# Cross attention: the 64-row products of a step in one block, values last, scores lagging by four steps

## The diff under test

Within a step the order SCORES, first UNIT, VALUES, second UNIT, side work, third UNIT becomes first UNIT, SCORES, other UNITs, side work, VALUES. Scores run 17 instead of 16 steps behind the unit products of the same tile number (`LAG` 3 to 4), which also extends the warm-up window by a step. SHIFT lies one step later, DEN and OUT one step later counted from the group's last scores (two steps on the common clock), and ScalarE takes `acc` one step later. Counts, shapes and buffers are the same.

```diff
-LAG = 3
+LAG = 4
 RING = 3
 WARM = KT + LAG + 1
@@
-        add(KT * (gr + 1) + 1, "SHIFT", gr)
-        add(after_scores(gr, 3), "DEN", gr)
+        add(KT * (gr + 1) + 2, "SHIFT", gr)
+        add(after_scores(gr, 4), "DEN", gr)
         if gr % 4 == 3:
-            add(after_scores(gr, 5), "OUT", gr // 4)
+            add(after_scores(gr, 6), "OUT", gr // 4)
@@
-            return scores + units[0:1] + values + units[1:2] + side.get(step, []) + units[2:]
+            return units[0:1] + scores + units[1:] + side.get(step, []) + values
@@
                 for step in range(first, last):
-                    v = score_step(step - 2)
+                    v = score_step(step - 3)
                     if v >= 0 and v % KT == KT - 1:
                         gr = v // KT
                         act.wait_ge(pv_mm, v + 1)
```

## The computation

```python
q = layernorm((x_query @ Wq).reshape(B, Nq, H, D).transpose(0, 2, 1, 3), ln_g, ln_b) * SCALE
k = layernorm(k, ln_g, ln_b)                     # k, v: x_context @ Wkv, split into heads
attn = jax.nn.softmax(jnp.einsum('bhqd,bhkd->bhqk', q, k), axis=-1)
out = jnp.einsum('bhqk,bhkd->bhqd', attn, v).transpose(0, 2, 1, 3).reshape(B, Nq, H * D) @ Wp + bp
```

## Baseline

| | us |
|---|---|
| median of 3 runs (lowest, highest) | 410.27 (408.42, 416.43) |
| profiled execution: its own time | 411.86 |
| its span on the slowest core (fastest core) | 410.3 (402.4) |
| busy on that core: TensorE, VectorE, ScalarE, GpSimd | 364.6, 239.2, 219.4, 79.4 |
| UNIT reductions on VectorE, 256 of them, busy | 134.6 |
| UNIT, VALUES, SCORES products on TensorE, busy | 76.0, 64.2, 45.9 |

### One profiled run, no edit

One profiled execution on the slowest core, in us unless ns is written; L12 is line 12 of the kernel. 1 busy time (PEld: TensorE's weight loads), 2 busy tenths in 40 slices (PEclk: granted clock), 3 DMA queues, 4 the chain that ended last, 5 costly groups with the idle time before them and its releaser, 6 DMA issues. The chain is left out here.

```text
span 410.3 us, 9587 instructions; the slowest of 8 cores (402.4 to 410.3 us)
## 1 busy us (share of the span) xinstructions
PE 364.6 (89%) x3082; PEld 172.8 (42%) x3082; DVE 239.2 (58%) x581; ACT 219.4 (53%) x358; POOL 79.4 (19%) x150
## 2 busy tenths in 40 slices
PE   7579796699999899999988998998998998999794
PEld 2247664335433333334433333435354545543342
DVE  0656553667798788898699799324539122422021
ACT  1183243453277678787667786894243246033344
POOL 4074045164000020000306025001001011200000
PEclk9689898899999999999999999999568569665568
DMA  6994222101222100000000000000000000000000
GB/s 179 322 306 129 90 107 104 79 2 37 84 106 107 74 2 2 2 2 2 0 2 4 2 2 2 2 2 2 1 0 2 1 2 0 2 2 2 0 2 26
DMA packets 6672, 18.37 MB, mean 45 GB/s; under 512 B 912, under 2 KB 2912, under 8 KB 6624
## 3 DMA queue, kind: packets, MB, share of 16 engines
q1 hardware_dynamic: 6128, 17.59, 12.5%
q10 hardware_dynamic: 496, 0.16, 0.2%
HBM read 15.84 MB, written 1.90 MB: 43 GB/s over the span
## 5 line engine op out<-in xcount | busy, mean ns | idle before, releaser
L1101 DVE TENSOR_REDUCE mpart<-ring 128x1 f32<-128x401 f32 x256 | 134.6, 570 | 24.9 <-PE ring L894 23.1
L1059 ACT ACTIVATE pT<-sT 128x1024 f32<-128x1024 f32 (+1 forms) x104 | 104.7, 1023 | 19.4 <-PE sT L910 17.7
L894 PE MATMUL ring<-Kst,Qu 64*128 64x401 f16 x256 | 76.0, 336 | 4.7 <-DVE mpart L1101 3.2
L925 PE MATMUL acc<-pT,v 128*9 128x256 f32 (+1 forms) x832 | 64.2, 381 | 0.0
L894 PEld LDWEIGHTS ring<-Kst,Qu 64*128 64x128 bf16 x256 | 22.6, 93 | 61.0 <-issue 55.6
L910 PE MATMUL sT<-Qs,Kst 64*128 64x256 bf16 (+1 forms) x416 | 45.9, 272 | 0.1
L1396 PE MATMUL lring<-l_masks,identb 128*128 128x128 bf16 x128 | 34.0, 266 | 0.0
L1678 DVE TENSOR_REDUCE c_nmax<-lring 128x2 f32<-128x256 f32 (+1 forms) x32 | 17.5, 556 | 27.2 <-PE lring L1396 27.0
L1393 PE MATMUL lring<-Qs,Kst 64*128 64x256 bf16 (+1 forms) x64 | 20.2, 315 | 6.2 <-ACT Qs L1567 6.2
L1575 ACT ACTIVATE Kst<-lring 128x512 f32<-128x512 f32 (+1 forms) x32 | 15.7, 490 | 18.5 <-PE lring L1396 18.4
L910 PEld LDWEIGHTS sT<-Qs,Kst 64*128 64x128 f16 (+1 forms) x416 | 17.2, 95 | 12.6 <-issue 8.9
(11 more groups left out here) (342 smaller groups left out, 514.4 us busy)
## 6 DMA issues: line engine op xcount, KB each, us to landing
Kst<-kscr SPq DMA_DIRECT2D x32, 200.1 KB
xnat<-in_x_rows_dram SPq DMA_DIRECT2D x4, 512.0 KB, 12.3
xcols<-in_x_cols_dram SPq DMA_DIRECT2D x4, 512.0 KB, 13.3
ctxT<-in_ctx_cols_dram SPq DMA_DIRECT2D x2, 800.5 KB, 11.0
kscr<-khl SPq DMA_DIRECT2D x4, 400.2 KB
wt<-in_weights_dram SPq DMA_DIRECT2D x1, 576.0 KB, 15.2
cm<-in_const_mats_dram SPq DMA_DIRECT2D x1, 512.0 KB, 13.5
wp<-in_wp_dram SPq DMA_DIRECT2D x2, 256.0 KB, 10.5
```

Of the source, the lines that this page charges most:

```text
L894: mm(bank("UNIT", n)[:, 0:UCOL], Qu[b][64 * o:64 * o + 64, 2 * q + i, P * half:P * half + P], keys.Kst[b][64 * o:64 * o + 64, 2 * q + i, 4 ...
L925: ins = mm(acc[32 * i:32 * i + HD + 1, 0:L], keys.v9[b][0:r, kt, 4 * q + i, :], pT[s % PBUF][0:r, i % 2, L * (i // 2):L * (i // 2) + L], s ...
L1059: activation(pT[s % PBUF][0:r, :, :], sT[s % 2][0:r, :, :], ACT.Exp).then_inc(exp_done, 1)
L1101: v.tensor_reduce(mpart[gr % 2][:, half, 2 * i + o, c:c + 1], bank("UNIT", n)[:, 0:UCOL], AX.X, ALU.max)\
```

## Measured

Run time went up by 2.0%.

| | before | after |
|---|---|---|
| median of the runs, us | 410.52 (408.42 to 416.43) | 419.25 (414.39 to 427.29) |
| ratio | | 1.0203, 95% interval 1.0132 to 1.0274 |
| the same, timed again in a later call (run 5 below) | 410.01 (407.46 to 417.95) | 420.49 (413.31 to 428.05); ratio 1.0155, 1.0086 to 1.0225 |
| profiled execution, own time | 411.86 | 418.42 |
| spans of its eight cores | 402.4 to 410.3 | 405.5 to 416.8 |

By the two ratios the kernel is slower by about 6 to 8 us. In some executions the cores of one die show a lower clock (0.81 against 0.88 in the run of 427.29 us), or the time is over 1.5 per cent above the kernel's fastest; the ratios leave these out, the medians do not, and of the later call's seven runs of the changed kernel only two count.

The account below looks back on a forecast made before the run. It took TensorE and VectorE as nearly balanced, with VectorE's starvation, 23.1 us, as what can be won. The terms -3 - 3.5 + 1.5 + 1.1 gave about -4 us: 406.3 us, range 398 to 413 us.

Parts of the forecast that it names:

- The longer lag adds one step, about 1.1 us: At the end: the longer lag adds one step without units, costing about 1.1 us.
- Up to 0.5 us a group at SHIFT, 3 us: At SHIFT: a step later GpSimd's split is done, saving up to 0.5 us in about 7 groups, 3 us.
- Half of 7 us from pairing, 3.5 us: In some 40 side steps: the second UNIT, no longer alone, saves 7 us of TensorE time; half counted, 3.5 us.
- The counter-way that was named: Side work and VALUES together starve VectorE, gaps 0.7 us at some 55 stops: +9 us, 419.6 us; over 2% slower: 0.10.
- Row halves that clash, 0.17 us each, 1.5 us in all: First UNIT more often shares the first score's row half: 0.17 us each, up to 0.5 a group, 1.5 us lost.

Follow-up runs that it names:

- run 5: The changed kernel timed again, unedited, against the kernel before: 420.49 us, ratio 1.0155 (1.0086 to 1.0225).

## Review

### Why the prediction was wrong

The prediction gave 406.3 us, 4 us less, and 398 to 413 us as its range; the kernel took 419.25 us, by the two ratios 6 to 8 us more. Core 1 is read below unless another is named. A UNIT is one of the products of which VectorE takes the maxima, SHIFT brings a group's maxima into the queries, VALUES multiply the exponentials by the values into one accumulator, and DEN makes the denominators from it.

The main cause is the end of the cross attention stage. From the last reduction of the maxima to the first one of the next stage the changed kernel takes 37.0 us (25.2 to the last `exp`, 11.8 behind it) where the kernel before takes 32.9 (23.1 + 9.8): 4.1 us, on all eight cores. The 2.0 us behind the last `exp` come from the wait of the last VALUES, and of the copy of their accumulator, behind the transposes of the next attention's queries. With these transposes alone put back behind the last DEN, this closing chain is 9.3 us instead of 11.8. The 2.1 us ahead of the last `exp` come with the added step, but the new order without it also adds 1.4 there; what collides was not taken apart.

- **"The longer lag adds one step, about 1.1 us."** This is the term that failed first. The prediction counted the step but did not look at what else lies at fixed steps there: the side work of the next stage kept its step numbers while VALUES, DEN and OUT moved by one or two, so they changed places in the queues of TensorE and ScalarE. The end of the stage measured 4.1 us more. The Trainium skill's page "TensorE: Matmul & The Clock Gate", in "Part 3: Packing small matmuls", says that matmuls start and end strictly in program order. The trace agrees at this place: the last VALUES had their input at 276.86 us and started at 280.29, behind transposes that waited for VectorE. Between products on different row halves it differs (last section), and there the measurement decides.
- **"Up to 0.5 us a group at SHIFT, 3 us."** The mechanism is there, the size holds only in a group without other side work: TensorE's 0.54 us wait for GpSimd is gone, VectorE's gaps there fall from 0.74 and 0.25 to 0.60 us, and the group takes 17.80 us instead of 18.22. Over all groups nothing is left: from the end of the first group's maxima to that of the last the time went from 147.1 to 147.5 us.
- **"Half of 7 us from pairing, 3.5 us."** This failed: the UNITs of a step were put in one block to save TensorE time. What a group is paced by is VectorE, and it counts when the next UNIT arrives, not how long TensorE is busy. UNITs in a block arrive in bursts, and side work and VALUES behind them make one long gap: VectorE waited 36 times instead of 53, but 0.68 instead of 0.44 us each, 24.4 us instead of 23.1.
- **The counter-way that was named** (side work and VALUES together starve VectorE, 419.6 us) was the right one in kind, and its 9 us too large: its gap of 0.7 us was met (0.68), but 36 times and not 55. With VALUES ahead of the side work and all else kept, the phase was 145.0 instead of 147.5 us, so the placement cost 2.5 us and hid what SHIFT had won. That its total came out near the measured 419.25 us is luck: of the 4.1 us at the end it held 1.1.
- **Row halves that clash, 0.17 us each, 1.5 us in all.** The reading failed, and with it the 7 us for pairing, which is the same 0.17 taken 40 times. A step of 1.22 us between VALUES was set against one of 1.05, as if its neighbours shared a row half and those of the other did not. Counted by their starts, both steps hold an even UNIT ahead of the scores and an odd one behind (8 and 9; 28 and 29 of their groups), and the kernel puts a UNIT on half `u % 2`: the halves meet alike in both. Before the change 17 steps with two UNITs and no side work meet like that, and ten of them took 1.05 us, so a shared half does not by itself cost 0.17. In the six of 1.21 to 1.25 us the second UNIT starts 0.14 or 0.15 us after VectorE has freed its buffer, the shortest delay in the trace, so they hold a wait for VectorE. After the change ten of 17 such steps took 1.12 to 1.30 us and twelve of the 13 with opposite halves 1.05 or 1.06; whether the halves or VectorE made them longer was not isolated. VectorE still ran 13 reductions in 6.49 us, 0.50 each, so where it sets the pace no loss shows.

With both places mended, VALUES ahead of the side work and the transposes behind the last DEN, the stretch from the first UNIT to the next stage is 203.5 us against 204.0 before and 208.2 with the change as it was. That shows what the two places cost. The rest of the change cancels: 0.3 us less up to the first group's maxima, 2.1 less from the first to the last group's maxima, 2.6 more from there to the last `exp`, 0.7 less behind it.

What stays open is the slowest core. The stretch explains 4.2 us on each core, and the middle core did move by 3.5 in the later call; the time of the slowest moved by 6 to 8. Single cores move by several us outside the stretch: core 1 spans 410.3 us in both profiles, since after the change its first UNIT starts 3.3 us earlier and its causal stage is 0.9 us shorter. In the profile of the changed kernel the slowest was core 6, with the granted clock at 0.61 of full from 80 to 90 us, just as the unit products begin, and 28.0 us to its first group's end instead of 23.7. The kernel before shows this on core 6 too (0.66, 26.9 us), so it is no mark of the change alone; but there core 6 passed the causal stage in 79.3 us, and afterwards in 83.8. A link to the change is suggested by the granted clock of the first 12 us of the causal stage: 0.64 or less on 15 of 24 profiled cores of the kernels whose closing chain is 11.7 us or longer (the change, the lag alone, VALUES ahead of the side work), on 3 of 32 where it is 9.9 or shorter (before, the order alone, the transposes put back, both edits). The windows view of core 7, in columns of stretch, length, busy us of TensorE, its weight loads, VectorE, ScalarE, GpSimd, granted TensorE clock, DMA share, GB/s; before the change:

```profile
274.00:286.00 12.00, 10.24 (x96) 6.22 (x92) 4.31 (x12) 7.08 (x13) 1.25 (x2) 1.00 0.01 1
286.00:298.00 12.00, 11.18 (x52) 5.39 (x52) 7.48 (x31) 3.05 (x7) 1.02 (x4) 0.71 0.01 2
```

and after:

```profile
274.00:286.00 12.00, 8.60 (x80) 5.41 (x76) 3.97 (x11) 5.01 (x11) 1.25 (x2) 1.00 0.00 0
286.00:298.00 12.00, 11.18 (x45) 4.73 (x45) 7.01 (x30) 3.04 (x8) 1.02 (x4) 0.55 0.01 2
```

TensorE is busy 8.6 instead of 10.2 us ahead of the causal stage, and the clock then stands nearer to its lower level (1.2 of 2.4 GHz). The causal stage itself took 82.3 us in the mean of those 24 cores and 81.5 in the other 32, so in the mean this is worth under 1 us, and no run isolated it.

### What to carry to other kernels

When a pipeline's lag is changed, list everything that lies at a fixed step near its end: work that doesn't move with the lag changes places with work that does, in each engine's queue, and the last items of a stage have nothing to hide behind. Where a consumer engine sets the pace, price a new order by the longest stretch without a product for it, not by the busy time that is saved. Undo one placement at a time: here each half of the change alone was slower in the middle (151.6 and 149.7 us) than both together (147.5), so their prices don't add.

### What the runs showed of the hardware

TensorE stood still in the first stage, in the middle of 64 instructions of equal small products, with nothing in the profile that it waited for. Timeline of core 0 of the kernel before, long ahead of the changed stage:

```profile
40.54 0.44 PE L322 MATMUL pc<-toep,vs 128*32 128x16 f32 x32
44.59 0.63 PE L322 MATMUL pc<-toep,vs 128*32 128x16 f32 x32 [3.61 <-issue]
```

The products stop after 32 of the 64 instructions, at the same one on other cores too. Such waits on this line add up to 3.6 us a core in the mean before the change, 2.6 after it, and 3.3 with the transposes put back; but 0.7, 0.4 and 0.7 us in the kernels with the order alone, the lag alone and VALUES ahead of the side work, and 0.1 us with both edits. None of these edits touches the first stage. So comparisons of whole times between such kernels may carry some 3 us of this: with both edits the time is 3.4 us under the kernel before, and the stage itself only 0.5. The Trainium skill's page "Runtime: NRT & Kernel Launch", in "Instruction fetch mechanics", says that instructions are streamed in blocks and that the cost of crossing one is mostly hidden. The 3.61 us above would not be hidden if that is what it is; no run here shows what the engine waited for.

Products on different row halves did not always start in the order of the program. Timeline of core 1 of the kernel before, between two VALUES; the program has one UNIT (L894), the four SCORES (L910), then the other UNIT:

```profile
164.74 0.34 PE L894 MATMUL ring<-Kst,Qu 64*128 64x401 f16 x1
164.74 0.44 PE L910 MATMUL sT<-Qs,Kst 64*128 64x256 bf16 x3
164.97 0.33 PE L894 MATMUL ring<-Kst,Qu 64*128 64x401 f16 x1
165.03 0.27 PE L910 MATMUL sT<-Qs,Kst 64*128 64x256 bf16 x1
```

By the profile's start times the second UNIT overtakes a score. On this core, in 34 of the 104 steps with scores, the last score, which the kernel marks by a semaphore, starts ahead of at least one of the three before it; after the change in 45.
